# Token table by one-hot matmuls, q and k head-outer, expert passes by choice with rows accumulated in DRAM, Wp and Wq loaded in pieces

## The edit

- The slot table is no longer scattered into DRAM. VectorE builds one-hot matrices of each token's slot, 16 times for four tiles and one choice, TensorE multiplies them (16 matmuls of 128x128 each time), and VectorE adds the result to a table in SBUF, one for each choice.
- q and k keep their columns in head-outer order, so the sum over the head's 64 columns reads neighbouring elements; v stays as it was.
- The experts run in two passes of 39 tiles: the first choice of every token, then the second, which walks each lane backwards. The first pass multiplies by the gate, adds the residual and scatters rows of 1028 f32 to `accd` in DRAM; the second gathers these rows, adds its own share, normalises and scatters straight to the output. The slot array and the combining stage are gone. VectorE reads both halves of `ps_o` in one instruction, where ScalarE copied them one by one.
- Wp and Wq are loaded in four pieces each, and the first five groups of the fuse run piece by piece.
- Normalised rows are stored every two tiles and not every four, in a ring of six.

```diff
-LANE = 24
-NS = NL * LANE
+NP = NT + E - 1
+NS = 2 * NP
+LANE = NP // NL
+AW = 1028
...
+    turns = [0, 0, 0, 1] + [2, 1, 0] * NP
     left = [LANE] * NL
-    order = []
-    for lane in [0, 0, 0, 1] + [2, 1, 0] * NS:
+    order, before = [], [None] * NL
+    for lane in turns:
         if left[lane]:
-            order.append((lane, LANE - left[lane]))
+            t = lane * LANE + LANE - left[lane]
             left[lane] -= 1
+            order.append((lane, t, before[lane]))
+            before[lane] = t
+    for i in range(LANE):
+        for lane in (2, 1, 0):
+            t = NP + lane * LANE + LANE - 1 - i
+            order.append((lane, t, before[lane]))
+            before[lane] = t
...
-    tokt = nc.dram_tensor("tokt", [E * CAP, 2], BF16, kind="Internal").ap()
-    yslot = nc.dram_tensor("yslot", [NS * 128, D], F32, kind="Internal").ap()
+    accd = nc.dram_tensor("accd", [T, AW], F32, kind="Internal").ap()
+    gatd = nc.dram_tensor("gatd", [T, 2], F32, kind="Internal").ap()
...
-    def scatter(g, grp):
-        g.wait_ge(d_sl, grp + 1)
-        for j in range(4 * grp, 4 * grp + 4):
-            for k in range(2):
-                g.indirect_dma_start(
-                    out=tokt[:, :],
-                    out_offset=bass.IndirectOffsetOnAxis(ap=su[:, k * NT + j:k * NT + j + 1], axis=0),
-                    in_=cb[:, 512 + 2 * j:514 + 2 * j], in_offset=None,
-                    bounds_check=bnd_t, oob_is_err=True).then_inc(sc[grp % 2], 16)
...
+        if s == NP:
+            g.wait_ge(d_xi, 2)
+        if s >= XG:
+            g.wait_ge(ta_tr, use_ta["g", s - XG] + 1)
+            if s - XG < NP:
+                g.wait_ge(o_ev, 2 * use_o["y", s - XG] + 2)
+        g.indirect_dma_start(out=c1024(xg, s % XG), out_offset=None, in_=r1n_hbm[:, :],
+                             in_offset=rows_of(xi_u, s), bounds_check=bnd_t,
+                             oob_is_err=True).then_inc(ld_xg[s % XG], 16)
+        if s < NP:
+            g.indirect_dma_start(out=gt[:, (s % XG) * 2:(s % XG) * 2 + 2], out_offset=None, in_=gatd[:, :],
+                                 in_offset=rows_of(xi_u, s), bounds_check=bnd_t,
+                                 oob_is_err=True).then_inc(ld_gt[s % XG], 16)
+
+    def a_scatter(g, s):
+        g.wait_ge(o_ev, 2 * use_o["y", s] + 2)
+        g.indirect_dma_start(out=accd[:, :], out_offset=rows_of(xs_u, s),
+                             in_=ab[:, (s % AB) * AW:(s % AB + 1) * AW], in_offset=None,
+                             bounds_check=bnd_t, oob_is_err=False).then_inc(sc_a[s % AB], 16)
+
+    def a_gather(g, s):
+        n = s - NP
+        if n == 0:
+            for i in range(AB):
+                g.wait_ge(sc_a[i], 16 * ((NP + AB - 1 - i) // AB))
+        if n >= AG:
+            g.wait_ge(o_ev, 2 * use_o["y", s - AG] + 2)
+        g.indirect_dma_start(out=ag[:, (n % AG) * AW:(n % AG + 1) * AW], out_offset=None, in_=accd[:, :],
+                             in_offset=rows_of(xi_u, s), bounds_check=bnd_t,
+                             oob_is_err=True).then_inc(ld_ag[n % AG], 16)
+
+    def o_scatter(g, s):
+        n = s - NP
+        g.wait_ge(n_o, n + 1)
+        g.indirect_dma_start(out=out_h[:, :], out_offset=rows_of(xs_u, s),
+                             in_=c1024(ot, n % OT), in_offset=None,
+                             bounds_check=bnd_t, oob_is_err=False).then_inc(sc_o[n % OT], 16)
+
...
-        g.dma_start(out=sview(wp_sb), in_=wview(wp)).then_inc(ld_wp, 16)
-        g.dma_start(out=sview(wx[0]), in_=wview(wqt)).then_inc(ld_w[0], 16)
+        for c in range(4):
+            k = slice(2 * c, 2 * c + 2)
+            g.dma_start(out=sview(wp_sb)[:, k, :], in_=wview(wp)[:, k, :]).then_inc(ld_c[c], 16)
+            g.dma_start(out=sview(wx[0])[:, k, :], in_=wview(wqt)[:, k, :]).then_inc(ld_c[c], 16)
...
-            if a >= 9 and (a - 9) % 4 == 0:
-                scatter(g, (a - 9) // 4)
...
+            if s in lane_next:
+                if order[lane_next[s]][1] >= NP:
+                    g.wait_ge(d_wi, 2)
+                g.wait_ge(j_mm, GA + 2 * s + 2)
+                w_gather(g, lane_next[s], False)
+            if s >= 1 and s - 1 in lane_next:
+                g.wait_ge(o_mm, 2 * use_o["y", s - 1] + 2)
+                w_gather(g, lane_next[s - 1], True)
             if s + 3 < NS:
                 x_gather(g, s + 3)
-        for i in range(3):
-            g.wait_ge(y_st[i], 16 * (NS // 3))
-        g.wait_ge(d_yi, 1)
-        for j in range(NT):
-            y_gather(g, j)
+            if 1 <= s <= NP:
+                a_scatter(g, s - 1)
+            if s >= NP:
+                a_gather(g, s)
+            if s >= NP + 2:
+                o_scatter(g, s - 2)
...
-        for i in range(2):
-            sp.wait_ge(sc[i], 16 * 8 * NG // 2)
-        for i in range(2):
-            sp.dma_start(out=tabs[:, i * 256:(i + 1) * 256],
-                         in_=tokt[i * 16384:(i + 1) * 16384, :].rearrange("(r q) c -> r (q c)", q=128)
-                         ).then_inc(ld_tab, 16)
-        for s in range(NS):
-            sp.wait_ge(y_ev, 2 * s + 2)
-            t = tile_of(s)
-            sp.dma_start(out=yslot[t * 128:(t + 1) * 128, :],
-                         in_=c1024(ysb, s % 3)).then_inc(y_st[s % 3], 16)
-        for j in range(NT):
-            if j >= CR:
-                sp.wait_ge(n_y, j - CR + 1)
-            sp.dma_start(out=c1024(rg, j % CR), in_=r1n_pj[:, j, :]).then_inc(ld_r[j % CR], 16)
-            if j >= 3 and j % 2 == 1:
-                store_out(sp, j // 2 - 1)
-        store_out(sp, NT // 2 - 1)
-        for i in range(2):
-            sp.wait_ge(st_o[i], 16 * (NT // 4))
-
-    def store_out(sp, m):
-        sp.wait_ge(n_o, 2 * m + 2)
-        sp.dma_start(out=out_pj[:, 2 * m:2 * m + 2, :],
-                     in_=ot[:, (m % 2) * 2048:(m % 2 + 1) * 2048].rearrange("p (j d) -> p j d", d=D)
-                     ).then_inc(st_o[m % 2], 16)
...
-        pe.wait_ge(ld_wp, 16)
+        for c in range(4):
+            pe.wait_ge(ld_c[c], 32)
+            for gi in range(5):
+                dc, jg = gi // 2, gi % 2
+                for kc in (2 * c, 2 * c + 1):
+                    mm = pe.matmul(fbank(gi), wp_sb[:, kc * 1024 + dc * 128:kc * 1024 + dc * 128 + 128],
+                                   wx[0][:, kc * 1024 + jg * 512:kc * 1024 + jg * 512 + 512],
+                                   start=(kc == 0), stop=(kc == NCH - 1))
+                if c == 3:
+                    mm.then_inc(f_mm, 1)
...
+    def pe_inv(pe, q):
+        pe.wait_ge(d_ab, q + 1)
+        pe.wait_ge(r_ex, min(NG, (2 * q + 4) // 4 + 1))
+        pe.wait_ge(d_ps, min(NG, (2 * q + 2) // 4 + 1))
+        if q >= 1:
+            pe.wait_ge(d_acc, q)
+        for i in range(2):
+            for c in range(4):
+                o = oh[:, c * 512:(c + 1) * 512]
+                for n in range(2):
+                    mm = pe.matmul(pr[:, 128 + i * 128:256 + i * 128], o[:, i * 128:(i + 1) * 128],
+                                   o[:, 256 + n * 128:384 + n * 128],
+                                   start=(c == 0 and n == 0), stop=(c == 3 and n == 1))
+        mm.then_inc(v_mm, 1)
+
...
+            act_ffn(a_, s)
+            if s > NP:
+                act_out(a_, s - 1)
+        act_out(a_, NS - 1)
 
...
-                        prod.rearrange("p (n d h) -> p n h d", n=3, h=NH), op=ALU.add, axis=AX.X)
+                        prod.rearrange("p (n h d) -> p n h d", n=3, h=NH), op=ALU.add, axis=AX.X)
...
+    def dve_onehot(v, q):
+        if q >= 1:
+            v.wait_ge(v_mm, q)
+        grp, k = q // 2, q % 2
+        for jj in range(4):
+            o = oh[:, jj * 512:(jj + 1) * 512]
+            c = jj * 2 + k
+            hi, lo = hl[:, c:c + 1], hl[:, 8 + c:9 + c]
+            v.tensor_scalar(o[:, 0:256], iota, hi, None, ALU.is_equal)
+            v.tensor_scalar(o[:, 256:384], iota[:, 0:128], lo, c_32p, ALU.is_equal, ALU.mult)
+            last = v.tensor_scalar(o[:, 384:512], iota[:, 0:128], lo, float(4 * grp + jj + 1),
+                                   ALU.is_equal, ALU.mult)
+        last.then_inc(d_ab, 1)
+
+    def dve_acc(v, q):
+        v.wait_ge(v_mm, q + 1)
+        v.drain()
+        if q < 2:
+            v.tensor_copy(acc[q % 2], pr[:, 128:384]).then_inc(d_acc, 1)
+        else:
+            v.tensor_tensor(acc[q % 2], pr[:, 128:384], acc[q % 2], ALU.add).then_inc(d_acc, 1)
+
+    def dve_table(v, ph):
...
+    def dve_first_half(v, s):
+        a = ab[:, (s % AB) * AW:(s % AB + 1) * AW]
+        g = gt[:, (s % XG) * 2:(s % XG) * 2 + 2]
+        v.wait_ge(ld_gt[s % XG], 16 * (s // XG + 1))
+        if s >= AB:
+            v.wait_ge(sc_a[s % AB], 16 * (s // AB))
+        v.tensor_copy(a[:, 1024:1025], g[:, 1:2])
+        v.wait_ge(o_mm, 2 * use_o["y", s] + 2)
+        v.scalar_tensor_tensor(a[:, 0:1024], po, g[:, 0:1], c1024(xg, s % XG), ALU.mult, ALU.add).then_inc(o_ev, 2)
+
+    def dve_second_half(v, s):
+        n = s - NP
```

(253 more changed lines are left out.)

478 lines of the change are left out of this document (206 added, 272 removed).

## What the kernel has to compute

```python
xp = x @ Wp.T + bp
q = ((xp @ Wq.T + bq) * scale).reshape(b, s, H, DH)      # B, S, D, H = 4, 8192, 1024, 16; DH = 64
k = (xp @ Wk.T + bk).reshape(b, s, H, DH)
v = (xp @ Wv.T + bv).reshape(b, s, H, DH)
idx = jnp.stack([(i - 1) % s, i, (i + 1) % s], axis=1)   # each token sees its two neighbours
scores = jnp.einsum('bshd,bsnhd->bshn', q, k[:, idx])
out = jnp.einsum('bshn,bsnhd->bshd', softmax(scores), v[:, idx])
x = layernorm(x + out @ Wo.T + bo)
top_w, sel = top_k(sigmoid(x @ router_w.T), 2)           # 8 experts, two choices for each token
top_w = top_w / (top_w.sum(-1) + 1e-20)
y = square(relu(x @ W1e)) @ W2e                          # for each expert, 1024 -> 1024 -> 1024
x = layernorm(x + sum over the two choices of top_w * y)
```

## Where the time went without the edit

| what | value |
|---|---|
| time before, median of 3 runs | 1940.33 us (1936.38 to 2034.92) |
| profiled execution, its own time | 1933.94 us |
| its span on the slowest core | 1932.2 us |
| spans of the 8 cores | 1901.7 to 1932.2 us |
| busy TensorE / VectorE / ScalarE / GpSimd | 1337.5 / 780.1 / 604.8 / 412.6 us |
| moved by DMA | 220.86 MB |
| chain that ended last | TensorE 52%, DMA 12%, unknown queue 12%, VectorE 11% |

### One profiled run, no edit

The page is one execution under the profiler, slowest core; times in us unless marked ns, Lnnn a source line. Parts: engine busy times, 40 slices in busy tenths (PEclk is TensorE's granted clock), DMA queues, the critical chain, the costliest instruction groups (busy, mean ns, idle before and its releaser), DMA issues.

```text
span 1932.2 us, 22738 instructions; the slowest of 8 cores (1901.7 to 1932.2 us)
## 1 busy us (share of the span) xinstructions
PE 1337.5 (69%) x7385; PEld 624.3 (32%) x7385; DVE 780.1 (40%) x1281; ACT 604.8 (31%) x1003; POOL 412.6 (21%) x438
## 2 busy tenths in 40 slices
PE   3988999387595875949672019999999999970000
PEld 1443444133242332414230004554555555530000
DVE  0112887266273644827381102111111111117776
ACT  1222444043141322314131003443444444433333
POOL 1100011102011020201002023333333333324332
PEclk9999999698697887969885559999999999995555
DMA  9599195999959899792204162735373345339997
GB/s 154 81 126 165 27 113 67 9 88 39 57 72 17 99 20 80 52 33 42 20 4 11 11 198 83 256 116 185 99 262 110 127 169 190 99 114 298 308 312 262
DMA packets 82957, 220.86 MB, mean 114 GB/s; under 512 B 26518, under 2 KB 27286, under 8 KB 77212
## 3 DMA queue, kind: packets, MB, share of 16 engines
q0 software_dynamic: 63392, 143.55, 54.7%
q1 hardware_dynamic: 19452, 75.87, 12.5%
HBM read 473.73 MB, written 96.63 MB: 295 GB/s over the span
## 4 chain that ended last, share of the span: by engine, by line
PE 52%; DMA 12%; another core or an unknown queue 12%; DVE 11%; issue 5%; ACT 4%; DVEq 3%; POOL 1%; ACTq 1%; SPq 0%; POOLq 0%
PE ps_o L688 12%; PE ps_j L665 11%; PE ps_j L583 11%; PE ps_o L606 4%; DMA rg<-r1n_hbm 4%; DVE scores L915 3%; PE ps_j L527 3%; DMA xg<-r1n_hbm,xidx_u 2%; DMA tokt<-cb_sb,slot_u 2%; PE ps_o L527 2%; PE ps_ta L652 2%; DMA wx<-wqt 2%; PE ps_tb L676 1%; PE ps_j L580 1%
## 5 line engine op out<-in xcount | busy, mean ns | idle before, releaser
L665 PE MATMUL ps_j<-w_l,xgT 128*128 128x512 bf16 x1152 | 264.2, 383 | 20.1 <-DMA w_l<-w1b,widx_u 20.1
L688 PE MATMUL ps_o<-w_l,aT 128*128 128x512 bf16 x1152 | 262.1, 381 | 2.1 <-ACT aT L830 1.6
L1105 DVE TENSOR_TENSOR a_sb<-hr 128x512 bf16<-128x512 bf16 x144 | 61.3, 426 | 478.1 <-ACT hr L858 478.1
L915 DVE TENSOR_REDUCE scores<-prod 128x48 f32<-128x3072 bf16 x32 | 182.2, 5695 | 2.9
L858 ACT ACTIVATE hr<-ps_j 128x512 bf16<-128x512 f32 x144 | 86.0, 597 | 240.8 <-PE ps_j L665 240.8
L665 PEld LDWEIGHTS ps_j<-w_l,xgT 128*128 128x128 bf16 x1152 | 110.6, 99 | 142.1 <-issue 25.4
L583 PE MATMUL ps_j<-cv,xT 128*128 128x512 bf16 x544 | 129.7, 391 | 32.0 <-ACT k_r L753 26.4
L688 PEld LDWEIGHTS ps_o<-w_l,aT 128*128 128x128 bf16 x1152 | 110.1, 98 | 122.8 <-issue 4.6
L837 ACT COPY ysb<-ps_o 128x512 f32<-128x512 f32 x144 | 84.4, 586 | 200.0 <-PE ps_o L688 200.0
L583 PE MATMUL ps_j<-cq,xT 128*128 128x512 bf16 x512 | 143.0, 430 | 0.0
L910 DVE TENSOR_TENSOR prod<-q_r,k_r 128x3072 bf16<-128x3072 bf16 (+2 forms) x42 | 56.9, 1376 | 205.4 <-ACT v_r L753 183.1
(11 more groups left out here) (166 smaller groups left out, 1613.4 us busy)
## 6 DMA issues: line engine op xcount, KB each, us to landing
yslot<-ysb SPq DMA_DIRECT2D x72, 512.0 KB, 3.0
w1b<-w POOLq DMA_DIRECT2D x32, 512.0 KB, 13.8
w2b<-w POOLq DMA_DIRECT2D x32, 512.0 KB, 55.4
out<-ot SPq DMA_DIRECT2D x16, 1024.0 KB, 9.8
x_r<-xs POOLq DMA_DIRECT2D x16, 512.0 KB, 33.4
r1n_hbm<-r1n SPq DMA_DIRECT2D x8, 1024.0 KB, 30.3
rg<-r1n_hbm SPq DMA_DIRECT2D x32, 256.0 KB, 11.7
wp_sb<-wp POOLq DMA_DIRECT2D x1, 2048.0 KB, 19.0
```

The lines of the kernel that those rows point to most:

```text
L665: mm = pe.matmul(pj[n % 3], xt[:, kc * 128:(kc + 1) * 128], w1s[lane][:, kc * 1024 + hf * 512:kc * 1024 + hf * 512 + 512], start=(kc == 0) ...
L688: mm = pe.matmul(c512(po, hf), at_[:, kc * 128:(kc + 1) * 128], w2s[lane][:, kc * 1024 + hf * 512:kc * 1024 + hf * 512 + 512], start=(kc = ...
L915: v.tensor_reduce(s48.rearrange("p (n h) -> p n h", h=NH), prod.rearrange("p (n d h) -> p n h d", n=3, h=NH), op=ALU.add, axis=AX.X)
```

## Measured

Faster: a run takes 16.5% less time than it did.

The changed kernel takes 1615.53 us (median of 4 runs, 1602.64 to 1652.34) where the kernel before takes 1938.36; the ratio is 0.8354, with a 95% interval of 0.8195 to 0.8512. The forecast of 1605 us with its range of 1530 to 1690 held.

What follows compares the result with a forecast made beforehand. Attention was taken as bound by TensorE where undisturbed; 1940 - 165 (attention) - 65 (table) + 106 (experts) - 194 (combining) - 5 (Wp, Wq pieces) = about 1617, lowered to 1605 us, range 1530 to 1690.

Steps and rivals of the forecast that it cites:

- Scatters as the cause of the stalls: Attention stage: unknown-queue releases, 12% of the span, recur every four tiles with the 4-byte scatters; the change removes them.
- the forecast's way to be slower: Conversion causes attention stalls, second pass waits near 13 us a tile, one-hot waits 5: about 1990 us; slower 0.01.
- Attention: Attention stage: 34 tiles x 19.3 us plus 30 us of drain, about 690 instead of 856; saves 165 us.
- VectorE isn't the limit there: Attention stage: VectorE's head sum, 5695 ns, gets shorter, but VectorE doesn't limit the stage.
- Table: Table stage, 115 us: scatter 45 and unknown queue 47 go, about 50 us remain; saves 65 us.
- Experts: Expert stage: 78 tiles at 7.8 us, 608, plus 25 at the start and 70 of stalls: 703; costs 106 us.
- Combining: Last stage, 204 us without a matmul, goes but for about 10 us; saves 194 us.
- a larger saving in attention: Attention stage might save more than 165 us, so the forecast was put at 1605 us instead of about 1617.

## Looking back

### Why the prediction was right, and where its terms were off

**Main cause.** The kernel got faster because the 64 scatters of 4-byte entries into DRAM are gone. With the scatters and the waits for their slot numbers put back the changed kernel took 1811.35 us, with the waits alone 1571.0 on the same chip, and attention took 834 us instead of 638; with the scatters and these waits left out the kernel before took 1669.52 us, on that chip too, instead of 1911.38. On evenly running cores the gain of 383 us splits up as follows, each amount from a run or a stage of the traces: scatters out of attention 207, scatters out of the table 66, the shorter head sum 24, experts and combining together 94 (805 us before, 711 after), the fuse 6; against that stand 14 us by which the last one-hot steps make the table longer (45 us, where the kernel before without scatters needs 31).

**Scatters as the cause of the stalls: right.** The prediction read from the windows that DMA engines were full at 12 GB/s in stretches that came back every four tiles, and put the idle time whose releaser the trace can't name down to the scatters. With GpSimd's waits for the slot numbers put back alone attention took 638 us, as in the changed kernel: it was not the order of work on that queue. The conversion of the weights, the suspect in the forecast's way to be slower, goes on in all these runs and fits under the matmuls in the changed kernel: DMA share 0.54, granted clock 0.99. It was slowed by the scatters and didn't cause the stalls: its pieces for the second expert weight landed 61.7 us after their issue in the kernel before, and 18.3 us when only the scatters were left out.

**Attention: right mechanism, saving too small (165 said, 231 measured).** The prediction took 18.4 us a tile from an undisturbed stretch, added nearly 1 us for the one-hot matmuls, and came to 19.3. Measured from the first to the last tile's projections (151.2 to 753.6 us, 33 intervals) a tile takes 18.25 us with the one-hot matmuls in it; over 34 tiles that is 36 us less than was said. The drain behind them took 17 us and not 30. The rest of the gap is the start of the sum: attention and its drain took 869 us before, and not 856.

**"VectorE isn't the limit there": wrong by 24 us.** The prediction gave the shorter head sum nothing, and VectorE's 39 us busy in a stretch of 50 look like room enough. Once the stalls were gone, VectorE still came to the front in about one tile of four, the one in which it also does the router work of a group of tiles: with the long head sum put back, attention took 662 us instead of 638, and the kernel before without scatters shows the same 663. Of the 75 us that the instruction saved a third counted.

**Table: nearly right (65 said, 52 measured).** The waits for the scatters and for an unnamed queue, 45 and 47 us, went. The prediction ended attention at 1016 us, where the last Wo matmul of that core starts at 1026.8, and so counted 10 us of it to the table. What stays is VectorE's chain, 45 us, longer than before by the last one-hot groups, which can only follow the last router result.

**Experts: right in kind and nearly in size (106 more said, 90 measured on an even core).** 78 tiles at 7.8 us make 608, and 85 us of stalls come on top (95 said). In the second pass the stalls come from weight loads moved ahead of gathered rows: without these loads the pass took 303 us instead of 344, about its 39 tiles at 7.8 us. On the lagging cores the term was too small: core 1 spent 797 us in the stage, where 703 were said.

**Combining: right (194 said, 184 measured).** The stage had no matmul, and its vector work now runs beside matmuls; 18 us of tail remain.

**The sum came out better than its terms.** They add up to a saving of 323 us, where an evenly running core gained 383. The median lies at 1615.53, and not near 1550, because some cores took 50 to 100 us longer in the expert stage. What holds these up is open: on core 1 of the profiled execution "another core or an unknown queue" makes up 26.4% of the chain from 820 to 1650 us, and ScalarE and GpSimd wait for up to 11 and 9 us with no releaser named. The forecast had left 12 us for a larger saving in attention, and nothing for the lag. That the median came within 11 us of 1605 is luck: the saving was some 60 us larger than the terms, the lag some 60 us long, and the two went against each other.

### What to carry to other kernels

Look for stretches in which the DMA share is high and the GB/s are low: many tiny writes to DRAM cost time here out of proportion to their bytes, in the transfers beside them and in engines that don't use the data, so the transfer that looks slow need not be the culprit. The small table of this kernel was better built on the chip, even with 256 matmuls and some 200 vector instructions. When a large stall goes, look again at the engine next in line: an instruction that the stall had hidden may now be worth shortening, and an average of its busy time can hide the one tile in four that counts.

### What the runs showed of the hardware

A group of eight scatters, 1024 entries of 4 bytes, was followed by stops of 16 to 44 us in TensorE's weight loads, VectorE, GpSimd and ScalarE, and for 20 us the DMA engines moved 7 to 8 GB/s while counted as more than fully busy; the last group before the table took 45 us to land. By the packets of the traces the time is in other transfers. In attention packets of 512 B and more took 661 us on each DMA engine in the kernel before (16,509 packets on core 5, the longest 41.7 us), and 330 us without scatters (16,387 on core 0, the longest 2.5 us). While the last group was on its way (1026 to 1071 us on core 7), GpSimd's queue with the scatters took 0.2% of the engines' time, and the queue with a plain store of rows 58.1% (packets, MB, share):

```profile
q1 hardware_dynamic: 103, 0.83, 58.1%
...
q0 software_dynamic: 96, 0.00, 0.2%
```

The Trainium skill, page "DMA: Bandwidth & Descriptors", section Specifications, says that below 512 B the engines read, modify and write; no run here shows whether that is what held the other transfers up. Why engines that wait for none of these writes stop as well stays open too: no row names a releaser. Loads of instructions did not end the stops: on core 7 no packet of the two instruction queues in the trace started between 330 and 400 us, while VectorE, GpSimd and ScalarE went on at 376, 378 and 388 us.

The same sum over 3072 bf16 elements took 5697 ns when its neighbours lay 16 elements apart and 3353 ns when they lay side by side. The Trainium skill, page "SBUF — State Buffer", section "Door 1: The DMA port swizzle", says that accesses which cross from one 16-byte line to the next pay a penalty; a step of 16 bf16 elements crosses one each time, and the trace agrees in kind; the size of the penalty is these two figures.
